# A kernel's last microseconds reordered: logarithm, Newton steps and the residual of the image next to last

## The chip, the core and the metric

The kernel runs on one core of one Trainium2 chip. The metric is device time in microseconds (us), from one execution to the next; the median of several executions is compared.

Engines are named as in the profile: PE is TensorE, PEld its weight loads, DVE is VectorE, ACT is ScalarE, POOL is GpSimd, SP is SyncE, which only issues DMAs here.

## What is computed

The input x holds 32 images of 32 x 32 positions with 128 channels. Two residual blocks follow each other, each behind a group normalization (32 groups of 4 channels, over all positions of an image).

```python
x = x + _L0_conv_ref(_gn(x), L0_conv_accumulators)
x = x + _L1_conv_ref(_gn(x), ..., L1_conv_adj_w, L1_conv_affine_w, L1_conv_affine_b, L1_conv_ln_g, L1_conv_ln_b)
```

The first block is, for each position, a product in the logarithmic domain with that position's 128 x 128 weights. The second block is attention over the 1024 positions of each image, and what follows it on each position is what matters here:

```python
A = jax.nn.softmax(5.0 * (A - max(A)))          # 1024 x 1024 for each image
h = einsum('bnm,bmc->bnc', A, x @ affine_w.T + affine_b)
mu, var = mean(h, channels), var(h, channels)
h = (h - mu) / jnp.sqrt(var + LN_EPS) * ln_g + ln_b
h = jnp.where(h >= 0, h, NEG_SLOPE * h)         # and x + h is the result
```

## The kernel before

Channels lie on the 128 partitions, positions along the free dimension. All 32 images stay in SBUF, in X. After the first block, the program of every engine runs through the attention of the images 0 to 31 in order; each image has two halves of 512 queries, and each half eight tiles of 128 keys. For a tile PE makes logits into one of four PSUM banks (SL[0] to SL[3], lines 1279 to 1289), ACT takes their exponentials (L602, L603), DVE splits these into an upper and a lower part (L926, L928), and PE adds the products with the values into the two PSUM banks OO[0] and OO[1] (lines 1291 to 1303). The instructions of each engine are written out by hand in one fixed order; between engines there are only semaphores. An engine that waits at one instruction holds back all that stand behind it.

The steps that finish an image b are spread over the images after it. ACT copies both halves and their squares out of PSUM (`take_output`, L612 and L613), into `out_of(b)` and `fac_of(b)`, which lie in SBUF. PE forms mean and mean square over the channels; ACT takes a logarithm and an exponential (L622, L628) to have about the inverse root; three steps of DVE (Newton's, L936 to L941) make it exact. The rows of factors and means go to DRAM and come back spread over all partitions (SP, `put_rq` L317 and `load_rq` L329 and L330). Then four steps follow in a chain:

- POOL, `scale_output(b)`: output times factor (L442), minus mean times factor (L444)
- ACT, `affine(b)`: gain and bias (L632)
- DVE, `leaky(b)`: the leaky step (L948)
- POOL, `add_residual(b)`: the sum with x (L450); then SP stores the image, `store(b)` (L337)

The last image is treated in two halves. Its first half goes the same way as the others, at half their width. Its second half has no time for a trip to DRAM: in `closing` PE spreads mean square and mean over all partitions by products with a constant matrix (L1334, into SL[0] and SL[1]), ACT takes logarithm and exponential at full width (L658, L660, into `last_y`), DVE subtracts the mean (L984), makes three Newton steps (L986, L989, L991) and multiplies by the factor (L995). ACT then applies gain and bias (L662), DVE the leaky step (L997) and the sum with x (L1001). The names: `last_out`, `last_sq` and `last_y` are places in SBUF of 128 x 512; B is 32, so that image B - 2 is image 30, the one next to last, and B - 1 is image 31.

Image 30 is finished inside this closing: its `affine` stands in ACT's program ahead of the last half's logarithm, its `leaky` is the first instruction of DVE's closing, and its residual is the last instruction of POOL. SP stores image 30, then the first half of image 31, and last the second half of image 31 (L363). DVE's closing ends with leaky step and sum of image 31's first half (L1004, L1008), which wait for POOL's and ACT's steps on that half.

The places of these steps in the programs of three engines before:

```python
# ACT, from L652                       # DVE, from L982
last_sq  <- Square(OO[1])              leaky(B - 2)
last_out <- Copy(OO[1])                last_out -= SL[1]              # L984
affine(B - 2)                          three Newton steps             # L986 to L991
last_y   <- Ln(SL[0])      # L658      last_sq = last_out * last_y    # L995
last_y   <- Exp(-0.5 ...)  # L660      leaky and sum, second half     # L997, L1001
last_out <- affine(last_sq) # L662     leaky and sum, first half      # L1004, L1008
affine(B - 1)
# POOL, from L467: scale_output(B - 1), add_residual(B - 2)
```

Of the kernel before, what the change touches and what calls it, by code (L numbers as in the profile page):

```python
# [9 lines left out]
ALU = mybir.AluOpType  # L10
# [4 lines left out]
B = 32  # L15
# [49 lines left out]
def build(nc, x, acc, adj_w, aff_w, aff_b, ln_g, ln_b, out, norm_rows, factor_rows):  # L65
    ctx = ExitStack()
    with ctx:
# [176 lines left out]
        def half(e):  # L244
            return slice(e * HW, (e + 1) * HW)
# [7 lines left out]
        def place(b):  # L253
            return b if b < B - AWAY else b - (B - AWAY)
# [32 lines left out]
        @block.sync  # L287
        def _(sp):
            sp.dma_start(adj_sb[:, :], adj_w).then_inc(params_loaded, 16)
            sp.dma_start(aff_sb[:, :], aff_w).then_inc(params_loaded, 16)  # L290
            for t, v in ((bcol, aff_b), (lbc, ln_b), (gcol, ln_g)):
                sp.dma_start(t[:, :], v.rearrange("(c o) -> c o", o=1)).then_inc(params_loaded, 16)
            for i in range(LOADS):
                sp.dma_start(X[:, i * IPL:(i + 1) * IPL, :],  # L294
                             x[:, i * IPL:(i + 1) * IPL, :]).then_inc(image_loaded[i], 16)
            for ch in range(NCH):
                if ch >= WS:
                    sp.wait_ge(products_ready, ch - WS + 1)
                sp.dma_start(Wt[:, ch % WS, :, :], acc[ch, :, :].rearrange("k (i s) -> k i s", s=C))\
                    .then_inc(weights_loaded[ch % WS], 16)  # L300

            def spill(i):
                sp.dma_start(out[B - AWAY + i, :, :], room[i]).then_inc(spilled[i], 16)

            def put_rn(b):
                sp.wait_ge(n2_steps, 3 * (b + 1))
                sp.dma_start(norm_rows[b, :].rearrange("(q n) -> q n", q=Q), n2y[0:P:32, :]).then_inc(n2_kept, 16)

            def load_rn(b):
                sp.wait_ge(n2_kept, 16 * b)  # L310

                sp.wait_ge(nTl_ready, b)
                sp.dma_start(SQ[:, :], norm_rows[b:b + 1, :].broadcast_to([P, NPOS])).then_inc(rn_loaded, 16)

            def put_rq(b):
                sp.wait_ge(q_steps, 4 * (b + 1))
                sp.dma_start(factor_rows[b, :, 0:width(b)].rearrange("t (q n) -> q t n", q=Q), rows_of(b)[0:P:32, :, :])\  # L317
                    .then_inc(q_kept, 16)

            def load_rq(b):  # L320
                sp.wait_ge(q_kept, 16 * (b + 1))
                if b == B - 1:
                    sp.wait_ge(nTl_ready, B)
                elif b:
                    sp.wait_ge(output_centred, b)
                else:
                    sp.wait_ge(stat_steps, 5 * NS)
                loaded = rq_loaded if b < B - 1 else last_rq_loaded
                sp.dma_start(fac_of(b), factor_rows[b, 1:2, 0:width(b)].broadcast_to([P, width(b)])).then_inc(loaded, 16)  # L329
                sp.dma_start(means_of(b), factor_rows[b, 0:1, 0:width(b)].broadcast_to([P, width(b)])).then_inc(loaded, 16)  # L330

            def store(b):
                if b < B - 1:
                    sp.wait_ge(residual_added, b + 1)
                else:
                    sp.wait_ge(last_added, 1)
                sp.dma_start(out[b, :, 0:width(b)], X[:, place(b), 0:width(b)]).then_inc(stored, 16)  # L337

            def bring_back(i):
                sp.dma_start(X[:, i, :], out[B - AWAY + i, :, :]).then_inc(returned, 16)  # L340

            def attention():
                sp.wait_ge(x_added, NCH)
                for i in range(AWAY):
                    spill(i)
                for b in range(-2, B + 2):
                    if b >= 2:
                        store(b - 2)
                    if 1 <= b + 2 < B:
                        put_rn(b + 2)  # L350
                        load_rn(b + 2)
                    if 1 <= b < B:
                        put_rq(b - 1)
                        load_rq(b - 1)
                    if BACK <= b < BACK + AWAY:
                        sp.wait_ge(stored, 16 * (BACK - 1))
                        sp.wait_ge(spilled[b - BACK], 16)
                        bring_back(b - BACK)
                    if b == B - 1:
                        put_rq(b)  # L360
                        load_rq(b)
                sp.wait_ge(last_steps, LAST)
                sp.dma_start(out[B - 1, :, half(1)], X[:, place(B - 1), half(1)]).then_inc(stored, 16)  # L363
                sp.wait_ge(stored, 16 * (B + 1))

            def general():
                with sp.Fori(0, B) as b:
                    sp.wait_ge(g_dve, b * GD + 5)
                    for q in range(Q):
                        sp.dma_start(SQ[:, q * QR:(q + 1) * QR], broadcast(n2y[32 * q:32 * q + 1, :])).then_inc(g_dma, 16)  # L370
                    for e in (0, 1):
                        at = GD_PREP + TT * GD_TILE + e * GD_FIN
                        sp.wait_ge(g_dve, b * GD + (at + GD_FIN))
                        sp.dma_start(out[bass.ds(b, 1), :, half(e)].rearrange("o c n -> (o c) n"),
                                     X[:, bass.ds(b, 1), half(e)].rearrange("c o n -> c (o n)")).then_inc(g_dma, 16)
                sp.wait_ge(g_dma, B * GM)

            sp.wait_ge(flag_ready, 1)
            bounded = sp.value_load(flag[0:1, 0:1], min_val=0, max_val=1)
            with sp.If(bounded == 1):  # L380
                attention()
            with sp.Else():
                general()

        @block.gpsimd
        def _(pool):
# [59 lines left out]
            def add_residual(b):  # L446

                pool.wait_ge(leaky_done, b + 1)
                xv = X[:, place(b), :]
                pool.tensor_tensor(xv, xv, out_of(b), ALU.add).then_inc(residual_added, 1)  # L450

            def attention():
                for e in (0, 1):
                    first_values_lower(e)
                unit_tokens(1)
                for b in range(B):
                    if b + 1 < B:
                        tokens_lower(b + 1)
                    if b >= 2:
                        add_residual(b - 2)  # L460
                    if b + 1 < B:
                        values_lower(b + 1)
                    if b + 2 < B:
                        unit_tokens(b + 2)
                    if b:
                        scale_output(b - 1)
                scale_output(B - 1)  # L467
                add_residual(B - 2)

            pool.wait_ge(flag_ready, 1)  # L470
            bounded = pool.value_load(flag[0:1, 0:1], min_val=0, max_val=1)
# [6 lines left out]
        def _(act):  # L478
# [171 lines left out]
            def closing():  # L650

                act.wait_ge(attended, UN * B)  # L652
                act.activation(last_sq, OO[1], ACT.Square).then_inc(output_taken, 1)
                act.activation(last_out, OO[1], ACT.Copy).then_inc(output_taken, 1)
                affine(B - 2)
                act.wait_ge(last_spread, 1)
                act.wait_ge(nTl_ready, B)
                act.activation(last_y, SL[0], ACT.Ln).then_inc(last_steps, 1)  # L658
                act.wait_ge(last_steps, 1)
                act.activation(last_y, last_y, ACT.Exp, scale=-0.5).then_inc(last_steps, 1)  # L660
                act.wait_ge(last_centred, 2)
                act.activation(last_out, last_sq, ACT.Identity, bias=lbc[:, :], scale=gcol[:, :]).then_inc(affine_done, 1)  # L662
                affine(B - 1)
# [71 lines left out]
        def _(dve):  # L735
# [243 lines left out]
                first_values_full(0)  # L979

            def closing():
                leaky(B - 2)  # L982
                dve.wait_ge(last_spread, 2)
                dve.tensor_tensor(last_out, last_out, SL[1], ALU.subtract).then_inc(last_centred, 1)  # L984
                dve.wait_ge(last_steps, 2)
# [2 lines left out]
                dve.wait_ge(last_steps, 3)  # L988
                dve.tensor_tensor(SL[0], SL[0], last_y, ALU.mult).then_inc(last_steps, 1)  # L989
                dve.wait_ge(last_steps, 4)  # L990
                dve.scalar_tensor_tensor(out=last_y, in0=SL[0], scalar=1.5, in1=last_y, op0=ALU.add, op1=ALU.mult)\  # L991
                    .then_inc(last_steps, 1)
                dve.wait_ge(last_steps, 5)
                dve.wait_ge(last_centred, 1)
                dve.tensor_tensor(last_sq, last_out, last_y, ALU.mult).then_inc(last_centred, 1)  # L995
                dve.wait_ge(affine_done, B)
                dve.scalar_tensor_tensor(out=last_out, in0=last_out, scalar=SLOPE, in1=last_out, op0=ALU.mult,  # L997
                                         op1=ALU.max).then_inc(last_steps, 1)
                dve.wait_ge(last_steps, 6)
                xv = X[:, place(B - 1), half(1)]  # L1000
                dve.tensor_tensor(xv, xv, last_out, ALU.add).then_inc(last_steps, 1)  # L1001

                dve.wait_ge(affine_done, B + 1)
                dve.scalar_tensor_tensor(out=out_of(B - 1), in0=out_of(B - 1), scalar=SLOPE, in1=out_of(B - 1),  # L1004
# [446 lines left out]
```

## Time and profile before

| | us |
|---|---|
| median of 3 runs | 1117.79 |
| lowest, highest | 1117.60, 1118.29 |
| span of the profiled execution | 1118.2 |
| PE busy | 1034.9 (93%) |
| ACT busy | 911.4 (82%) |
| DVE busy | 804.3 (72%) |
| POOL busy | 536.2 (48%) |

The profile holds one execution, and its own time is its span, from the first instruction to the last: 1118.2, or 0.4 above the median and inside the range of the three runs. All times within it count from the span's start. The first block ends at about 230 us, the attention of the 32 images follows, and PE's last product of attention ends at 1100.9. The stretch that the change touches is what comes after that: 17.3 us in which PE only makes the two products of line 1334, and DVE, ACT, POOL and the DMAs finish images 30 and 31.

### The profile page before, as it was taken

The page shows a single profiled execution, that of the slowest core. Times are in us where ns is not written, and L with a number is a line of the kernel's source. Part 1 is how long each engine was busy: PE and PEld are TensorE (multiplying, and loading weights), DVE is VectorE, ACT ScalarE, POOL GpSimd, SP SyncE. Part 2 cuts the span into 40 slices and gives each one's busy share as a digit, 9 for nine tenths or more (in the row PEclk, how much of TensorE's full clock was granted, in tenths as well). Part 3 has the DMA queues.
Part 4 walks back from the last instruction along what each step waited for, and adds up shares of the span by engine and source line. Part 5 has one row for each costly group of instructions (what it writes and reads, how often), then busy time and mean ns, then how long its engine had stood idle before and what let it go on. Part 6 is the DMA issues. An engine that isn't in the chain of part 4 may idle for free.

```text
span 1118.2 us, 19802 instructions
## 1 busy us (share of the span) xinstructions
PE 1034.9 (93%) x7144; PEld 784.9 (70%) x7144; DVE 804.3 (72%) x1385; ACT 911.4 (82%) x1703; POOL 536.2 (48%) x267
## 2 busy tenths in 40 slices
PE   1199999968999999999999999999999999999994
PEld 0055555546887877777777777777777788777772
DVE  7723555578777777777777777777777777777776
ACT  1699999538888888888888888888888888888784
POOL 0044455503355555555555555555555555555543
PEclk9999999969999999999999999999999999999998
DMA  8989999730122222222322222223222222222213
GB/s 358 397 330 403 411 404 406 312 151 19 57 77 77 77 76 77 76 76 76 105 104 96 101 107 96 95 80 100 86 77 77 76 76 76 77 77 77 76 57 115
DMA packets 33421, 159.13 MB, mean 142 GB/s; under 512 B 4268, under 2 KB 4904, under 8 KB 23080
## 3 DMA queue, kind: packets, MB, share of 16 engines
q1 hardware_dynamic: 33320, 157.82, 37.1%
q8 instruction: 59, 0.97, 0.4%
q14 instruction: 42, 0.34, 0.1%
HBM read 136.97 MB, written 20.83 MB: 141 GB/s over the span
## 4 chain that ended last, share of the span: by engine, by line
PE 84%; DMA 7%; DVE 4%; ACT 1%; issue 1%; POOL 1%; SPq 1%; POOLq 0%; ACTq 0%; DVEq 0%
PE PS L1207 22%; PE PS L1208 21%; PE PS L1209 21%; PE PS L1225 5%; DMA Wt<-acc 4%; PE PS L1184 4%; PE PS L1174 4%; PE PS L1219 2%; PE PS L1195 2%; DMA X<-x 2%; DVE st L751 2%; PE PS L1213 2%; DMA NU<-factor_rows 0%; SPq L294 0%; PE PS L1240 0%
## 5 line engine op out<-in xcount | busy, mean ns | idle before, releaser
L928 DVE TENSOR_TENSOR Pl<-PS,Ph 128x512 fp32r<-128x512 f32 x512 | 348.1, 690 | 183.6 <-ACT PS L603 178.7
L602 ACT ACTIVATE Ph<-PS 128x512 fp32r<-128x512 f32 x384 | 235.0, 612 | 94.8 <-PE PS L1209 92.1
L603 ACT ACTIVATE PS<-PS 128x512 f32<-128x512 f32 x512 | 305.7, 611 | 7.9 <-PE PS L1209 7.9
L1207 PE MATMUL PS<-Ph,hh 128*128 128x512 f32 x512 | 206.4, 403 | 0.3 <-DVE Pl L928 0.3
L1208 PE MATMUL PS<-Pl,hh 128*128 128x512 f32 x512 | 200.0, 391 | 0.0
L1207 PE MATMUL PS<-uTh,nTh 128*128 128x512 f32 x512 | 199.9, 390 | 0.0
L1209 PE MATMUL PS<-uTh,nTl 128*128 128x512 f32 x512 | 199.6, 390 | 0.0
L1208 PE MATMUL PS<-uTl,nTh 128*128 128x512 f32 x512 | 199.6, 390 | 0.0
L1209 PE MATMUL PS<-Ph,hl 128*128 128x512 f32 x512 | 199.5, 390 | 0.0
L425 POOL TENSOR_TENSOR hl<-X,hh 128x1024 fp32r<-128x1024 f32 (+1 forms) x33 | 77.2, 2339 | 195.4 <-ACT hh L587 169.1
L408 POOL TENSOR_TENSOR LL<-LL 128x512 f32<-128x512 f32 x64 | 82.6, 1290 | 137.5 <-ACT LL L500 137.5
L1207 PEld LDWEIGHTS PS<-Ph,hh 128*128 128x128 f32 x512 | 96.2, 188 | 46.7 <-issue 25.9
L450 POOL TENSOR_TENSOR X<-X 128x1024 f32<-128x1024 f32 x31 | 74.4, 2400 | 102.0 <-DVE X L948 102.0
L850 DVE TENSOR_TENSOR X<-PS,X 128x512 f32<-128x512 f32 x64 | 44.3, 692 | 95.7 <-PE PS L1195 95.7
L1207 PEld LDWEIGHTS PS<-uTh,nTh 128*128 128x128 f32 x512 | 96.2, 188 | 20.8
L1209 PEld LDWEIGHTS PS<-Ph,hl 128*128 128x128 f32 x512 | 96.1, 188 | 20.5
L1209 PEld LDWEIGHTS PS<-uTh,nTl 128*128 128x128 f32 x512 | 96.1, 188 | 20.5
L1208 PEld LDWEIGHTS PS<-uTl,nTh 128*128 128x128 f32 x512 | 96.1, 188 | 20.3
L1208 PEld LDWEIGHTS PS<-Pl,hh 128*128 128x128 f32 x512 | 96.3, 188 | 17.5
L492 ACT ACTIVATE ET<-X,NB,RS 128x128 f32<-128x128 f32 x256 | 104.3, 483 | 1.7 <-DVE NB L820 1.7
L442 POOL TENSOR_TENSOR X<-X 128x1024 f32<-128x1024 f32 (+1 forms) x32 | 76.8, 2401 | 43.5 <-DMA NU<-factor_rows 42.1
L926 DVE CAST Ph<-PS 128x512 fp32r<-128x512 f32 x128 | 87.4, 683 | 3.0 <-ACT PS L603 3.0
(136 smaller groups left out, 1595.5 us busy)
## 6 DMA issues: line engine op xcount, KB each, us to landing
Wt<-acc SPq DMA_DIRECT2D x64, 1024.0 KB, 7.5
out<-X SPq DMA_DIRECT2D x38, 512.0 KB, 2.6
X<-x SPq DMA_DIRECT2D x16, 1024.0 KB, 19.7
SQ<-norm_rows SPq DMA_DIRECT2D x31, 512.0 KB, 3.7
X<-factor_rows SPq DMA_DIRECT2D x31, 512.0 KB, 4.1
NU<-factor_rows SPq DMA_DIRECT2D x31, 512.0 KB, 5.0
X<-out SPq DMA_DIRECT2D x7, 512.0 KB, 5.8
out<-X SPq DMA_DIRECT2D x2, 256.0 KB, 2.4
```

What stands on the lines that cost most here:

```text
L408: pool.tensor_tensor(LL[:, c % 2, 0, :], LL[:, c % 2, 0, :], LL[:, c % 2, 1, :], ALU.subtract)\
L425: return pool.tensor_tensor(hl_.rearrange("p t c -> p (t c)"), hf_, hh_.rearrange("p t c -> p (t c)").bitcast(F32), ALU.subtract)
L442: pool.tensor_tensor(fac_of(b), out_of(b), fac_of(b), ALU.mult).then_inc(output_weighted, 1)
L450: pool.tensor_tensor(xv, xv, out_of(b), ALU.add).then_inc(residual_added, 1)
L492: act.activation(ET[:, g % 2, b, :], X[:, b, g * GP:(g + 1) * GP], ACT.Exp, bias=NB[:, b:b + 1], scale=RS[:, b:b + 1]).then_inc(exps_ready, 1)
L602: act.activation(Ph[:, g % RING, :], sl, ACT.Exp, scale=SHARP)
L603: act.activation(sl, sl, ACT.Exp, scale=SHARP).then_inc(weights_ready, 1)
L926: dve.tensor_copy(Ph[:, r, :], SL[r]).then_inc(weights_cast, 1)
L928: dve.tensor_tensor(Pl[:, r, :], SL[r], Ph[:, r, :].bitcast(F32), ALU.subtract)\
L1207: pe.matmul(out_, lh, rh, start=start, stop=False)
L1208: pe.matmul(out_, lh, rl, start=False, stop=False)
L1209: return pe.matmul(out_, ll, rh, start=False, stop=stop)
```

## The change

Four things change in the closing, and nothing ahead of it:

- ACT: `affine(B - 2)` moves from ahead of the last half's logarithm to behind its exponential.
- DVE: `leaky(B - 2)` moves from the head of the closing to behind the product with the factor.
- The residual of image B - 2 moves from POOL to DVE, between the second half's sum and the first half's leaky step. It is one `tensor_tensor` of 128 x 1024.
- The third Newton step writes its result to SL[0], in PSUM, instead of `last_y` in SBUF; the product with the factor reads it there.

SP's stores follow: the second half of image 31 is stored first, then image 30, then the first half of image 31.

```diff
@@ SP, attention
-                for b in range(-2, B + 2):
+                for b in range(-2, B):
                     if b >= 2:
                         store(b - 2)
@@
                 sp.wait_ge(last_steps, LAST)
                 sp.dma_start(out[B - 1, :, half(1)], X[:, place(B - 1), half(1)]).then_inc(stored, 16)
+                store(B - 2)
+                store(B - 1)
@@ POOL, attention
                 scale_output(B - 1)
-                add_residual(B - 2)
@@ ACT, closing
                 act.activation(last_out, OO[1], ACT.Copy).then_inc(output_taken, 1)
-                affine(B - 2)
                 act.wait_ge(last_spread, 1)
                 act.wait_ge(nTl_ready, B)
                 act.activation(last_y, SL[0], ACT.Ln).then_inc(last_steps, 1)
                 act.wait_ge(last_steps, 1)
                 act.activation(last_y, last_y, ACT.Exp, scale=-0.5).then_inc(last_steps, 1)
+                affine(B - 2)
                 act.wait_ge(last_centred, 2)
@@ DVE, closing
-                leaky(B - 2)
                 dve.wait_ge(last_spread, 2)
@@
-                dve.scalar_tensor_tensor(out=last_y, in0=SL[0], scalar=1.5, in1=last_y, op0=ALU.add, op1=ALU.mult)\
+                dve.scalar_tensor_tensor(out=SL[0], in0=SL[0], scalar=1.5, in1=last_y, op0=ALU.add, op1=ALU.mult)\
                     .then_inc(last_steps, 1)
                 dve.wait_ge(last_steps, 5)
                 dve.wait_ge(last_centred, 1)
-                dve.tensor_tensor(last_sq, last_out, last_y, ALU.mult).then_inc(last_centred, 1)
+                dve.tensor_tensor(last_sq, last_out, SL[0], ALU.mult).then_inc(last_centred, 1)
+                leaky(B - 2)
                 dve.wait_ge(affine_done, B)
@@
                 dve.tensor_tensor(xv, xv, last_out, ALU.add).then_inc(last_steps, 1)
+
+                dve.wait_ge(leaky_done, B - 1)
+                xv = X[:, place(B - 2), :]
+                dve.tensor_tensor(xv, xv, out_of(B - 2), ALU.add).then_inc(residual_added, 1)
```

## Rows read from the trace of the kernel before

**Rows 1.** The page, busy time of PE over the whole span, with its share:

```profile
PE 1034.9 (93%) x7144; PEld 784.9 (70%) x7144; DVE 804.3 (72%) x1385; ACT 911.4 (82%) x1703; POOL 536.2 (48%) x267
```

**Rows 2.** Busy time by stretch: stretch, length, then each engine; PEclk is granted clock:

```profile
1080.00:1100.90 20.90, 20.90 (x98) 14.99 (x96) 15.13 (x26) 15.80 (x31) 6.76 (x3) 1.00 0.23 77
```

**Rows 3.** The chain that ended last, from 1085 us on: start, us, what:

```profile
1093.38 5.08 DMA NU<-factor_rows
...
1108.58 2.62 DVE X L995
```

**Rows 4.** Line 1334 by itself: engine, count, ns min/median/max, first and last start:

```profile
L1334 PE MATMUL PS<-X,Dm x4: 592/592/696, 1101.6 to 1103.0; 128*128 128x512 f32 x4
```

**Rows 5.** Timeline, PE and ACT after 1101: start, us, engine, line, [idle before <-releaser]:

```profile
1101.59 1.98 PE L1334 MATMUL PS<-X,Dm 128*128 128x512 f32 x4 [0.69 <-ACT X L653]
1102.12 0.19 PEld L1334 LDWEIGHTS PS<-X,Dm 128*128 128x128 f32 x1 [0.24 <-ACT X L654]
1102.55 0.19 PEld L1334 LDWEIGHTS PS<-X,Dm 128*128 128x128 f32 x1 [0.24 <-issue]
1103.38 1.24 ACT L632 ACTIVATE X<-X,lbc,gcol 128x1024 f32<-128x1024 f32 x1 [1.36 <-POOL X L444]
1104.53 0.58 ACT L658 ACTIVATE SQ<-PS 128x512 f32<-128x512 f32 x1
1105.14 0.63 ACT L660 ACTIVATE SQ<-SQ 128x512 f32<-128x512 f32 x1
...
1111.23 0.81 ACT L662 ACTIVATE X<-X,lbc,gcol 128x512 f32<-128x512 f32 x1 [5.46 <-DVE X L995]
```

**Rows 6.** Timeline of DVE from 1100 to the end:

```profile
1104.65 1.23 DVE L948 SCALAR_TENSOR_TENSOR X<-X 128x1024 f32<-128x1024 f32 x1 [4.77 <-ACT X L632]
1105.80 0.68 DVE L984 TENSOR_TENSOR X<-X,PS 128x512 f32<-128x512 f32 x1
1106.39 0.69 DVE L986 SCALAR_TENSOR_TENSOR PS<-PS,SQ 128x512 f32<-128x512 f32 x1
1107.12 0.70 DVE L989 TENSOR_TENSOR PS<-PS,SQ 128x512 f32<-128x512 f32 x1
1107.86 0.69 DVE L991 SCALAR_TENSOR_TENSOR SQ<-PS,SQ 128x512 f32<-128x512 f32 x1
1108.58 2.62 DVE L995 TENSOR_TENSOR X<-X,SQ 128x512 f32<-128x512 f32 x1
1112.08 0.69 DVE L997 SCALAR_TENSOR_TENSOR X<-X 128x512 f32<-128x512 f32 x1 [0.88 <-ACT X L662]
1112.80 0.69 DVE L1001 TENSOR_TENSOR X<-X 128x512 f32<-128x512 f32 x1
1113.41 0.68 DVE L1004 SCALAR_TENSOR_TENSOR X<-X 128x512 f32<-128x512 f32 x1
1114.13 0.69 DVE L1008 TENSOR_TENSOR X<-X 128x512 f32<-128x512 f32 x1
```

**Rows 7.** Timeline of POOL from 1101 to the end:

```profile
1101.00 2.34 POOL L444 TENSOR_TENSOR X<-X,NU 128x1024 f32<-128x1024 f32 x1
1104.69 2.32 POOL L442 TENSOR_TENSOR X<-X 128x512 f32<-128x512 f32 x1 [1.34 <-DMA SQ<-factor_rows]
1107.09 1.27 POOL L444 TENSOR_TENSOR X<-X,SQ 128x512 f32<-128x512 f32 x1
1108.31 2.34 POOL L450 TENSOR_TENSOR X<-X 128x1024 f32<-128x1024 f32 x1
```

**Rows 8.** POOL by line and shape, a half-width product elsewhere: busy us, mean ns:

```profile
L425 POOL TENSOR_TENSOR hl<-X,hh 128x512 fp32r<-128x512 f32 x2 | 2.6, 1280 | 26.2 <-ACT hh L592 26.2
```

**Rows 9.** SP's last issues, and the landing time of the 256 KB stores:

```profile
1110.67 4.52 SPq L337 DMA_DIRECT2D out<-X  x2
1115.24 0.67 SPq L363 DMA_DIRECT2D out<-X  x1
...
out<-X SPq DMA_DIRECT2D x2, 256.0 KB, 2.4
```

**Rows 10.** Waits put down to "issue": us in total, times, longest:

```profile
PEld PS L1213 <- issue: 13.3, 30, 3.1
PEld PS L1150 <- issue: 5.2, 1, 5.2
```

## The prediction, made before the changed kernel was run

> **What bounds the kernel now.** I read the page first: PE is busy 93% of the span [rows 1], and in the 20.9 us up to 1100.90 it is busy without a gap, at full granted clock [rows 2]. Up to there no instruction of the change has run and the order ahead of it is untouched, so I take those 1100.90 us as given. The question is the end, and there the chain of waits is the view to read. It doesn't follow PE: it comes from the trip of image 30's rows through DRAM [rows 3], goes over POOL's two steps and ACT's gain and bias for image 30, then along DVE to the last instruction.
>
> Next come the timelines of the single engines. DVE idles 4.77 us until ACT's L632 for image 30 has ended, and starts at 1104.65 [rows 6]; from then on it is almost never free. ACT waits 1.36 us for POOL before that L632, although what the last half's logarithm (L658) needs is ready earlier: the logarithm stands behind it in program order and runs at 1104.53 [rows 5]. Then one row stands out, L995: a 128 x 512 product that takes 2.62, where nine other steps on DVE of that width, or twice it, take 0.68 to 0.70 or 1.23 [rows 6]. It starts at 1108.58, while POOL adds image 30's residual from 1108.31 to 1110.65 (L450) [rows 7], and ends at 1111.20, which is 0.55 behind POOL's end. So DVE stood until POOL had finished. ACT (L662) and DVE's last four steps can only follow. So two things make the end late: the last half's chain starts behind image 30's, and it is held up for 1.93 us (2.62 less 0.69) by image 30's residual.
>
> **What holds whom on DVE and POOL.** L986 and L989, which read one operand from PSUM, take 0.69 and 0.70 beside a busy POOL; L995 reads both from SBUF and is held. The other way round: POOL's half-width L442 takes 2.32 [rows 7], where a half-width product takes 1.28 [rows 8]; it began 0.04 after DVE's L948, which has both operands in SBUF and ends at 1105.88. So the one that comes first has its time, and the other starts about when it is done. The Trainium skill says so too ("SBUF — State Buffer", section "Who interferes with whom": a VectorE instruction with two SBUF inputs contends with a GpSimd instruction that reads SBUF, the second one blocked in full; with one such input at most it doesn't). By it the factor in PSUM frees L995 from POOL, but the leaky step that follows it, with two SBUF inputs, is open to the same hold.
>
> **The change part by part, as a new timeline.** I move the rows of before to their new places, keeping the distance from start to start that two neighbours have in the trace.
>
> *PE and ACT.* L1334 is two products of two pieces each, 0.59 a piece [rows 4]. The third and fourth load their weights at 1102.12 and 1102.55 [rows 5], each while the piece before runs; so pieces follow at 0.43, the second starts at 1102.12 and ends at 1102.71, and the last ends at 1103.57 (1101.59 + 1.98). The logarithm can start at 1102.75, with the 0.04 that a wait takes elsewhere. L660 starts 0.61 later, as now, at 1103.36, and ends at 1103.99; it was 1105.77. L632 of image 30 goes behind it, from about 1103.9 to 1105.1. POOL has freed it at 1103.34 (1101.00 + 2.34) [rows 7], so it waits for nothing. What is queued behind it on ACT is L662, not due before 1107.1: the move costs nothing; the cover is 2 us, and without it L662 would be late one for one.
>
> *DVE up to the factor.* L984 waits for the second product only: 1103.61 instead of 1105.80. The distances to L986, L989, L991 and L995 are 0.59, 0.73, 0.74 and 0.72 [rows 6], so L995 starts at 1106.39. L986 needs L660's end, 1103.99, and starts at 1104.20: no wait. L991 now writes PSUM, as L986 and L989 do at the same price; L995 now reads PSUM, as L984 does in 0.68. POOL meanwhile has both its halves of image 31, from 1104.69: 1.28 each, the first no longer held by L948, 0.08 between them, so until 1107.3. L995 takes 0.68 and ends at 1107.07. It was 1111.20: 4.13 earlier, 2.19 of it from the earlier start and 1.94 from the hold.
>
> *DVE after it.* Leaky of image 30 is next, at 1107.00, while POOL's second half still runs for 0.3. Not held it would end at 1108.22 (1.22 long). Held, it ends about 1.08 after POOL (0.55 for L995 of half the width, plus 0.53 for another 512 elements, which is L948 less L984's width): 1108.39. I take the hold, 0.17. L662 runs beside it from 1107.10 to 1107.91, so L997 doesn't wait for ACT, as it does now (0.88). Where the leaky step goes it costs 1.15 on the path, which is what it cost ahead of L984; it was partly hidden there behind the wait for L660. L997 starts at 1108.32; L1001 0.72 later, at 1109.04; the new residual 0.61 after that, at 1109.65. No row shows a sum of 1024 columns from SBUF on DVE alone; L1001 and L997 cost the same at 512, so I take L948's 1.23 for it, 1.15 from start to start, with ends 1.1 and 1.4 (twice 0.69). L1004 starts at 1110.80, and its input has been ready since about 1108.7 (POOL's 1107.3, then 0.8 on ACT behind L662). L1008 follows at 1111.52 and ends at 1112.21. It was 1114.82: 2.61 earlier. So of 4.13 gained at the factor, 1.5 goes back, because image 30's leaky step and its residual now lie on DVE's path. What is late next is DVE itself, busy from 1103.6 to the end.
>
> *POOL* loses L450, 2.34, and ends at 1107.3; nobody waits for it then.
>
> *SP and the tail.* Now L1008 releases the store of image 31's first half, and behind it the second half's store goes out at 1115.24 [rows 9]: 0.42 after L1008's end, though its data was ready at 1113.49. Landing takes 2.4 [rows 9], so 1117.7, and the span ends 0.5 later. After, the second half goes out at about 1109.8 and image 30 at 1110.9, each on its own, and only the first half's store follows L1008, at 1112.24. It lands at 1114.6 and the span ends at 1115.0 to 1115.1. Image 30's 512 KB precede it by 1.3 on the same queue; as the two halves now share their time too, I leave 2.4, with 2.0 and 2.9 as ends. The tail is 0.4 to 0.5 shorter than before.
>
> Sum: 2.6 at DVE's end and 0.5 in the tail, 3.1 of 1118.2, so 1115.1 for the profiled execution. That one lies 0.4 above the median; from the median, 1117.79 less 3.1 is **1114.7**.
>
> **Rivals.**
>
> 1. *POOL's hold moves to the leaky step.* If POOL's first half takes the 2.32 that its row shows, or its rows land a microsecond later, L444 runs as before from 1107.09 to 1108.36, just ahead of DVE's leaky step. That then ends at 1109.44 rather than 1108.39, 1.05 later, and the end with it: 1115.75. For it: L948 and L444 would meet within 0.1 us. Against: the 2.32 is explained by L948, which is gone from there. Were DVE first, POOL would wait instead, and L1004's input would still be in time.
>
> 2. *The statistics come later than PE's rows say.* Ends of products are modelled. What before proves is only that the first was there by 1104.53 (L658) and the second by 1105.80 (L984). If these were the true times, DVE would start no earlier: L984 at 1105.80, L991 as before, L995 ends at 1109.26, and with the steps behind it (1.15 and 1.15 for image 30, 0.72, 0.61, 0.72 and 0.69) L1008 ends at about 1114.2. With the tail that is 1.1 less than now: 1116.7. Against: product and ACT's read follow closely wherever ACT waits for PE.
>
> 3. *Slower: a load of code on DVE's path.* DVE's closing gets longer and its instructions lie elsewhere. If the sequencer ran dry once after 1103.6, DVE would stand. Such idle time is put down to "issue"; the longest in the steady part is 3.1, on PE, and 5.2 at PE's first product [rows 10]. It decides from 3.1 on; at 5.2 the time is 1117.79 - 3.1 + 5.2 = 1119.9. Against: between DVE's rows there is nothing over 0.05 that no releaser explains.
>
> 4. *The factor in PSUM does nothing.* With L450 gone, only the last 0.9 of POOL's L444 meets L995; from SBUF, L995 would end at 1107.86, and the leaky step would then go free. That is part of the forecast, not a time of its own: PSUM is worth 0.5 to 0.6 here, the removal of L450 the rest of 1.94.
>
> **How the numbers follow.** Forecast 0.75 (1114.7, by itself 1114.0 to 1115.4); rival 1 0.12 (1115.75); rival 2 0.09 (1116.7); rival 3 0.04 (1119.9). Low end: leaky not held (0.17) and a landing of 2.0 (0.4) give 1114.1, less 0.2 for the spread of the runs: 1113.9. High end: rival 1 with 0.3 for the dearer residual: 1116.05, so 1116.1; what is left out is rivals 2 and 3, 0.13. A measurement of this kernel can tell 0.2% from no change, 2.24 us, so faster means under 1115.55. Rival 1 lies on that line, a third of it below: faster 0.79, same 0.17, slower 0.04.
>
> **What would show it.** L658 at about 1102.8 and L984 at 1103.6 (else rival 2); L995 at 0.7, with POOL's L442 near 1.3; leaky of image 30 ending by 1108.4 (1109.4: rival 1); L1008 2.6 earlier; the span's end 2.8 behind L1008 instead of 3.4. A span above 1116.5 would refute the timeline; an idle DVE after 1103.6 would show where.

## The result, and the profile after

| | before | after |
|---|---|---|
| median, us | 1119.71 (20 runs) | 1117.47 (20 runs) |
| lowest, highest | 1117.60, 1125.65 | 1115.40, 1121.31 |
| ratio of the times, 95% interval | | 0.9979 (0.9969 to 0.9988) |
| span of the profiled execution | 1118.2 | 1115.6 |

The change makes the kernel 0.21% faster, 2.24 us from median to median. The forecast was 3.1 us less, at 1114.7, with 1113.9 to 1116.1 as range: the sign was right, the forecast gain lies inside the interval (1.3 to 3.5 us), and the absolute time is 1.4 us above the range's end. The ratio in the table is not exactly that of the two medians, which is 0.9980.

The same views as before, of the changed kernel. First PE and ACT after the last product of attention, which ends 0.69 ahead of line 1339, at 1100.67 (start, us, engine, line, then what the engine was idle for); these rows answer to [rows 5]:

```profile
1101.36 1.98 PE L1339 MATMUL PS<-X,Dm 128*128 128x512 f32 x4 [0.69 <-ACT X L654]
...
1102.52 0.60 ACT L658 ACTIVATE SQ<-PS 128x512 f32<-128x512 f32 x1 [0.73 <-PE PS L1339]
1103.15 0.63 ACT L660 ACTIVATE SQ<-SQ 128x512 f32<-128x512 f32 x1
1103.68 1.22 ACT L633 ACTIVATE X<-X,lbc,gcol 128x1024 f32<-128x1024 f32 x1
1106.90 0.81 ACT L663 ACTIVATE X<-X,lbc,gcol 128x512 f32<-128x512 f32 x1 [1.99 <-DVE X L995]
```

Then DVE to its end, which answers to [rows 6]; L949 is image 30's leaky step, L1006 its residual:

```profile
1103.38 0.69 DVE L984 TENSOR_TENSOR X<-X,PS 128x512 f32<-128x512 f32 x1 [3.73 <-PE PS L1339]
1103.98 0.69 DVE L986 SCALAR_TENSOR_TENSOR PS<-PS,SQ 128x512 f32<-128x512 f32 x1
1104.71 0.70 DVE L989 TENSOR_TENSOR PS<-PS,SQ 128x512 f32<-128x512 f32 x1
1105.44 0.70 DVE L991 SCALAR_TENSOR_TENSOR PS<-PS,SQ 128x512 f32<-128x512 f32 x1
1106.17 0.69 DVE L995 TENSOR_TENSOR X<-X,PS 128x512 f32<-128x512 f32 x1
1106.78 1.69 DVE L949 SCALAR_TENSOR_TENSOR X<-X 128x1024 f32<-128x1024 f32 x1
1108.39 0.68 DVE L998 SCALAR_TENSOR_TENSOR X<-X 128x512 f32<-128x512 f32 x1
1109.11 0.69 DVE L1002 TENSOR_TENSOR X<-X 128x512 f32<-128x512 f32 x1
1109.71 1.22 DVE L1006 TENSOR_TENSOR X<-X 128x1024 f32<-128x1024 f32 x1
1110.85 0.69 DVE L1009 SCALAR_TENSOR_TENSOR X<-X 128x512 f32<-128x512 f32 x1
1111.57 0.69 DVE L1013 TENSOR_TENSOR X<-X 128x512 f32<-128x512 f32 x1
```

And POOL's two half-width steps of image 31, and SP's last issues, which answer to [rows 7, 9]:

```profile
1104.78 1.26 POOL L444 TENSOR_TENSOR X<-X 128x512 f32<-128x512 f32 x1 [2.13 <-DMA SQ<-factor_rows]
1106.12 1.26 POOL L446 TENSOR_TENSOR X<-X,SQ 128x512 f32<-128x512 f32 x1
...
1109.82 0.34 SPq L363 DMA_DIRECT2D out<-X  x1
1110.96 1.67 SPq L337 DMA_DIRECT2D out<-X  x2
```

DVE is no longer started by ACT's L632 but by PE's product, and from 1103.38 on it has no idle time. L995 takes 0.69 instead of 2.62. One step is longer than its work: L949, 1.69 instead of 1.23, ends at 1108.47, 1.09 behind POOL's L446 (1107.38).

The measure for everything that follows is the closing: from the end of PE's last attention product (the start of the products of line 1334, 1339 or their like, less the 0.69 of the idle time that every profile shows before them) to the span's end. It leaves out all that happens ahead of the change. Of before it is 1118.2 - 1100.90 = 17.3 us, of after 1115.6 - 1100.67 = 14.9 us: 2.3 or 2.4 less, and the medians lie 2.24 apart. A view gives the span to 0.1, so the closing, and the last column of the table below, are good to 0.1.

### The profile page after: what moved, and what is told of

Its sections match the earlier page's. It is cut to its first block, busy times and chain, and to the rows that moved or that the text cites. A ratio compares the mean times of both kernels' runs of the same rounds, so it can differ in the third digit from the quotient of the medians.

```text
span 1115.6 us, 19802 instructions
## 1 busy us (share of the span) xinstructions
PE 1035.7 (93%) x7144; PEld 784.4 (70%) x7144; DVE 803.4 (72%) x1386; ACT 911.5 (82%) x1703; POOL 533.1 (48%) x266
## 4 chain that ended last, share of the span: by engine, by line
PE 86%; DMA 6%; DVE 4%; ACT 1%; issue 1%; POOL 1%; SPq 1%; POOLq 0%; ACTq 0%; DVEq 0%
PE PS L1212 22%; PE PS L1213 22%; PE PS L1214 22%; PE PS L1230 5%; PE PS L1189 5%; PE PS L1179 4%; DMA Wt<-acc 3%; PE PS L1200 2%; PE PS L1224 2%; DMA X<-x 2%; DVE st L752 2%; PE PS L1218 2%; SPq L294 0%; PE PS L1245 0%; ACT ET L493 0%
## 5 line engine op out<-in xcount | busy, mean ns | idle before, releaser
L452 POOL TENSOR_TENSOR X<-X 128x1024 f32<-128x1024 f32 x30 | 72.1, 2404 | 103.3 <-DVE X L949 103.3
```

## The experiments

The kernels differ from before or after only in the closing. The theory under test is that POOL and DVE hold each other where POOL reads SBUF and DVE reads two operands from SBUF, so that each part of the change frees DVE at another point; the rivals stand with each run. Line numbers shift by a few from kernel to kernel; L995, the product with the factor, is L994, L996 or L998 in some. One table for all, in us:

| kernel | PE's last attention product ends | factor product (L995) | DVE's end, from there | closing | DVE's end to span's end |
|---|---|---|---|---|---|
| before | 1100.90 | 2.62 | 13.92 | 17.3 | 3.4 |
| before, again | 1102.58 | 2.61 | 13.80 | 17.1 | 3.3 |
| factor in PSUM alone | 1100.32 | 0.69 | 12.09 | 15.5 | 3.4 |
| residual on DVE alone | 1102.21 | 0.69 | 12.99 | 16.4 | 3.4 |
| order alone | 1103.33 | 1.41 | 12.72 | 15.9 | 3.1 |
| after, factor in SBUF | 1103.42 | 1.51 | 11.94 | 15.3 | 3.3 |
| after | 1100.67 | 0.69 | 11.59 | 14.9 | 3.3 |
| after, again | 1100.98 | 0.69 | 11.51 | 14.9 | 3.4 |
| after, without image 30's store | 1101.46 | 0.69 | 11.28 | 14.0 | 2.8 |
| residual and store first | 1103.16 | 0.69 | 11.25 | 14.2 | 3.0 |
| residual and store first, again | 1100.70 | 0.69 | 11.26 | 14.3 | 3.0 |

**The factor in PSUM alone.**

```diff
-                dve.scalar_tensor_tensor(out=last_y, in0=SL[0], scalar=1.5, in1=last_y, op0=ALU.add, op1=ALU.mult)\
+                dve.scalar_tensor_tensor(out=SL[0], in0=SL[0], scalar=1.5, in1=last_y, op0=ALU.add, op1=ALU.mult)\
...
-                dve.tensor_tensor(last_sq, last_out, last_y, ALU.mult).then_inc(last_centred, 1)
+                dve.tensor_tensor(last_sq, last_out, SL[0], ALU.mult).then_inc(last_centred, 1)
```

> The kernel before with one edit: the third Newton step writes PSUM and the product with the factor reads it there. Counted from the end of PE's last attention product, DVE ended at 13.9 us before and the span at 17.3; the changed kernel has 11.6 and 14.9. Theory (POOL's residual of image 30 holds whatever DVE instruction has two SBUF inputs): L995 takes 0.7 instead of 2.6, but the hold moves to L997, whose inputs are both in SBUF and which is due at 9.3 while POOL runs until 9.75; L997 takes about 1.05 instead of 0.69. DVE ends at 12.3 to 12.4, the span at 15.7. Rival (L995 was late for another reason than the port): L995 stays at 2.6 and the span at 17.3.

Measured: DVE's end 12.1, closing 15.5. In its timeline the hold is gone from L995 and stands, smaller, on the next step with two SBUF inputs:

```profile
1103.81 1.23 DVE L948 SCALAR_TENSOR_TENSOR X<-X 128x1024 f32<-128x1024 f32 x1 [4.51 <-ACT X L632]
...
1107.75 0.69 DVE L995 TENSOR_TENSOR X<-X,PS 128x512 f32<-128x512 f32 x1
1109.32 1.04 DVE L997 SCALAR_TENSOR_TENSOR X<-X 128x512 f32<-128x512 f32 x1 [0.88 <-ACT X L662]
...
1104.44 1.73 POOL L442 TENSOR_TENSOR X<-X 128x512 f32<-128x512 f32 x1 [1.93 <-DMA SQ<-factor_rows]
...
1107.47 2.34 POOL L450 TENSOR_TENSOR X<-X 128x1024 f32<-128x1024 f32 x1
```

L995 runs wholly beside POOL's L450 and takes 0.69; L997 ends at 1110.36, 0.55 behind POOL's end at 1109.81, as L995 did in before. The rival falls. Two lines bring 1.8 us of the closing by themselves. POOL's L442 meets the hold the other way round: it began while L948 ran and took 1.73, where its like takes 1.26 in the changed kernel.

**The residual on DVE alone.** POOL's last instruction goes, DVE gets the sum of image 30 behind L1001, and the stores take the new order; these parts of the diff are the ones shown above.

> The kernel before with image 30's residual on DVE and the stores in the new order; order on ACT, place of the leaky step and factor in SBUF as before. Theory: with POOL idle from about 7.5 us (counted from the end of PE's last attention product) L995 takes 0.69 though both its inputs lie in SBUF; L997 waits for ACT's L662 for 0.9; the new residual costs 1.15. DVE ends at 13.1 to 13.2 instead of 13.9, the span at 16.5. Rival (an SBUF factor is slow in itself): L995 2.6, DVE at 15.

Measured: DVE's end 13.0, closing 16.4. The product with the factor still reads both operands from SBUF and takes 0.69, because POOL stopped at 1109.51, before it begins:

```profile
1109.74 0.69 DVE L996 TENSOR_TENSOR X<-X,SQ 128x512 f32<-128x512 f32 x1
...
1108.24 1.27 POOL L446 TENSOR_TENSOR X<-X,SQ 128x512 f32<-128x512 f32 x1
```

So an operand in SBUF costs nothing in itself here; POOL's running beside it does.

**The order alone.** `affine(B - 2)` on ACT and `leaky(B - 2)` on DVE move as in the diff above; POOL keeps the residual, the factor stays in SBUF.

> The kernel before with the order alone: ACT's affine of image 30 behind the last half's exponential, DVE's leaky step of image 30 behind the product with the factor. The residual stays on POOL, the factor in SBUF. Theory: L984 starts at 2.7 us (counted from the end of PE's last attention product) instead of 4.9; L995 is held by POOL's half-width steps until about 6.4 to 6.7 and takes 1.4 to 1.8; POOL's residual then meets L997 or L1001, one of which takes over 2. DVE ends at 12.5 to 13.2, the span at 15.9 to 16.6. Rival (the order brings all of it): DVE at 11.6, the span at 14.9.

Measured: DVE's end 12.7, closing 15.9, inside the first theory's figures. DVE starts 2.71 after PE's last product, as in the changed kernel, but the hold now falls on three instructions, L994, L450 and L1001:

```profile
1108.83 1.41 DVE L994 TENSOR_TENSOR X<-X,SQ 128x512 f32<-128x512 f32 x1
1111.30 0.68 DVE L997 SCALAR_TENSOR_TENSOR X<-X 128x512 f32<-128x512 f32 x1
1111.46 2.72 POOL L450 TENSOR_TENSOR X<-X 128x1024 f32<-128x1024 f32 x1 [1.76 <-DVE X L948]
1112.01 2.71 DVE L1001 TENSOR_TENSOR X<-X 128x512 f32<-128x512 f32 x1
```

POOL's residual comes 0.16 after L997 has begun and is 0.38 longer than its usual 2.34: it waits for DVE. Then L1001 waits for POOL (1114.18) and ends 0.54 later. The one that comes first is done first, both ways, in four lines. The Trainium skill has this rule ("SBUF — State Buffer", section "Who interferes with whom"); these rows agree with it.

**The changed kernel with the factor in SBUF.** The first experiment's edit, undone in the changed kernel.

> The changed kernel with the factor back in SBUF. Theory: L995 is held until POOL's second half-width step ends, takes about 1.7 instead of 0.69; the leaky step behind it then goes free, 1.22 instead of 1.69. DVE ends 0.6 later than in the changed kernel, at 12.2 instead of 11.6 from the end of PE's last attention product, the span at 15.5 instead of 14.9. Rival (with POOL's residual gone the place of the factor doesn't matter): no change, 14.9.

Measured: L995 takes 1.51 and the leaky step behind it 1.21; DVE's end 11.94, 0.35 later than after and not 0.6, closing 15.3.

```profile
1108.92 1.51 DVE L995 TENSOR_TENSOR X<-X,SQ 128x512 f32<-128x512 f32 x1
1110.35 1.21 DVE L949 SCALAR_TENSOR_TENSOR X<-X 128x1024 f32<-128x1024 f32 x1
...
1107.28 1.27 POOL L444 TENSOR_TENSOR X<-X 128x512 f32<-128x512 f32 x1 [1.61 <-DMA SQ<-factor_rows]
1108.62 1.26 POOL L446 TENSOR_TENSOR X<-X,SQ 128x512 f32<-128x512 f32 x1
```

The direction is the theory's. L995 ends 0.55 behind POOL's end (1109.88), so its size depends on when POOL's two half-width steps run: they began 3.86 after PE's last product here and 4.11 in the profile of after. An estimate for POOL at 4.11 moves L995 and all behind it by those 0.25, and the difference is 0.6. The next run's kernel, with the factor in PSUM and POOL at 3.80, bears this out: its DVE end is 0.66 earlier than here, 0.06 of it by POOL.

**Without image 30's store.** The changed kernel, with the store of image 30 left out; SP's last wait counts one store less.

```diff
-                store(B - 2)
                 store(B - 1)
-                sp.wait_ge(stored, 16 * (B + 1))
+                sp.wait_ge(stored, 16 * B)
```

> The changed kernel without image 30's store; the rest, image 30's residual too, is as it was. This leaves image 30 out of the output. The forecast had the tail (from DVE's last end to the span's end) 0.4 to 0.5 shorter than before's 3.4, and it is 3.3. Theory: the 512 KB of image 30, issued 1.3 us ahead of the last store, still take the DMA engines when that store's turn comes. Without them the last store lands in 2.0 us, as the lone 256 KB store does in the changed kernel, and the tail is 2.3 to 2.5; from the end of PE's last attention product to the span's end 13.9 to 14.1 instead of 14.9. Rival (a last store has this landing in any case): tail 3.3, 14.9.

Measured: closing 14.0, as the theory said, but a third of the gain has another reason. The tail is 2.8, not 2.3 to 2.5; DVE ended 0.3 earlier (POOL's steps began 3.80 after PE's last product and held the leaky step less, 1.37). The landing of the last store, of 256 KB, from the views of DMAs in that store's stretch, first of after and then of this kernel:

```profile
out<-X SPq DMA_DIRECT2D x1, 256.0 KB, 2.9
```

```profile
out<-X SPq DMA_DIRECT2D x1, 256.0 KB, 2.3
```

So image 30's 512 KB ahead of it cost the last store 0.6 us. They are not the whole difference to the 2.0 in which the first 256 KB store, of image 31's second half, lands in both kernels; where the other 0.3 comes from stays open.

**Before, again.** No edit.

> The kernel before, unchanged, for another profile. Two theories on why the forecast's absolute time was too low while the closing came nearly as forecast. First: a time is the span plus 1.7 to 1.9 us that the span doesn't show, and what differs from one execution to the next lies ahead of PE's last attention product (1100.3 to 1103.4 in the five other profiles); then the closing is 17.3 us here too, within 0.3, whatever the time. Rival: the closing itself spreads by a microsecond or more, so that its length in one profile says little.

Measured: closing 17.1, L995 2.61, DVE's end 13.80, though this execution took 1121.54 and its span 1119.7. The first theory holds: the closing repeats within 0.2, and the time is the span plus 1.84. Where executions differ is ahead of the closing: PE's last product ends between 1100.3 and 1103.4 in the table. The two profiles of before are 1.7 apart there, and most of that arises in one place. The stretch from 258.7 to 261.9 us, first of before and then of this profile (PEclk is the third number from the end):

```profile
258.70:261.90 3.20, 2.78 (x18) 1.99 (x19) 3.16 (x8) 0.50 (x2) 0.00 (x0) 1.00 0.00 0
```

```profile
258.70:261.90 3.20, 3.05 (x13) 1.89 (x14) 3.17 (x9) 0.00 (x0) 0.00 (x0) 0.50 0.00 0
```

Before has the upper level of granted clock there (2.4 GHz), this profile the lower one (1.2). The same instruction of ACT just ahead of that place and behind it, first in before and then here:

```profile
256.39 0.59 ACT L602 ACTIVATE Ph<-PS 128x512 fp32r<-128x512 f32 x1
265.02 0.60 ACT L602 ACTIVATE Ph<-PS 128x512 fp32r<-128x512 f32 x1
```

```profile
256.12 0.59 ACT L602 ACTIVATE Ph<-PS 128x512 fp32r<-128x512 f32 x1
265.98 0.60 ACT L602 ACTIVATE Ph<-PS 128x512 fp32r<-128x512 f32 x1
```

This profile is 0.27 ahead before the place and 0.96 behind after it, so 1.2 us go there. Why the clock fell here and not in before isn't shown: PE had stood for DVE in both just before, 2.5 us here and 2.7 there. The other 0.7 comes later, at the full clock in both, and stays open. Nor are all late profiles explained so: the first run of the kernel described next has a mean granted clock of 0.82 from 222 to 260, the highest of all the profiles, and ends PE's last product at 1103.16. The change touches nothing there.

**Residual and store first: a version that uses both findings.**

```diff
                 affine(B - 2)
+                act.activation(affine_copy, fac_of(B - 2), ACT.Identity, bias=lbc[:, :], scale=gcol[:, :]).then_inc(affine_done, 1)
...
-                leaky(B - 2)
+                dve.wait_ge(affine_done, B)
+                dve.scalar_tensor_tensor(out=out_of(B - 2), in0=affine_copy, scalar=SLOPE, in1=out_of(B - 2),
+                                         op0=ALU.mult, op1=ALU.max).then_inc(leaky_done, 1)
+                dve.wait_ge(leaky_done, B - 1)
+                xv = X[:, place(B - 2), :]
+                dve.tensor_tensor(xv, xv, out_of(B - 2), ALU.add).then_inc(residual_added, 1)
...
```

`affine_copy` is the pair of PSUM banks OO[0] and OO[1]. The residual goes from its later place, and SP stores image 30 first.

> The changed kernel with two more edits. ACT writes image 30's gain-and-bias result twice, to SBUF and to PSUM, and the leaky step reads one input from each; image 30's residual and its store come directly behind its leaky step, ahead of the second half's steps. Theory (two SBUF inputs are what POOL holds, and the last store is late behind image 30's 512 KB): the leaky step takes 1.22 instead of 1.69, DVE ends at 11.1 from the end of PE's last attention product instead of 11.6, the store of image 30 goes out 1.8 us earlier and the tail is 2.4 instead of 3.3; together 13.5 instead of 14.9, and 3.7 us (0.33%) under the kernel before. Rival (ACT's second copy or the order delays L663's part): DVE at 11.6 or later, and over 14.5 in all.

Measured: 1117.50 (12 runs) beside 1121.80 of before (17 runs), ratio 0.9965 (0.9951 to 0.9979); closing 14.2, DVE's end 11.25. The medians are 4.3 apart, more than the 2.9 to 3.1 that the closing lost; the interval, 2.4 to 5.5 us, holds both.

```profile
1109.28 1.22 DVE L1000 SCALAR_TENSOR_TENSOR X<-PS,X 128x1024 f32<-128x1024 f32 x1
1110.53 1.23 DVE L1004 TENSOR_TENSOR X<-X 128x1024 f32<-128x1024 f32 x1
...
1108.45 1.27 POOL L448 TENSOR_TENSOR X<-X,SQ 128x512 f32<-128x512 f32 x1
```

The leaky step with one operand from PSUM begins while POOL still runs (until 1109.72) and takes 1.22. The closing is 0.7 shorter than after's and not 1.4: the residual waits for the leaky step just ahead of it, so they follow at 1.25 and not 1.15, and the tail is 3.0, with the last store landing in 2.5, though image 30's store went out 2.7 ahead of it. The store between the two, of image 31's second half, went out 1.3 behind image 30's (the last row is from the view of DMAs in that store's stretch):

```profile
1111.79 0.34 SPq L339 DMA_DIRECT2D out<-X  x1
...
1113.11 0.35 SPq L366 DMA_DIRECT2D out<-X  x1
...
out<-X SPq DMA_DIRECT2D x1, 256.0 KB, 2.0
```

It landed in 2.0 all the same, as a first store does. So 512 KB issued 1.3 ahead don't delay every store that follows them; what made the last store of the changed kernel late beyond that distance stays open.

**After and this version, again,** on one chip with before.

> The changed kernel once more, timed beside the kernel before on the same chip. Theory (the gain is what the closing lost, 17.1 to 17.3 less 14.9, and the rest of a time's spread has nothing to do with the change): closing 14.9 within 0.3, DVE's end at 11.3 to 11.6 according to where POOL's half-width steps fall; 2.2 to 2.4 us or 0.20% under the kernel before, within an interval of some 0.1% to either side. Rival (the changed program also shifts the work ahead of the closing): a difference from before of under 1 or over 3.5 us while the closing stays at 14.9.

> The kernel of e7_residual_first once more, beside the changed kernel and the kernel before on one chip. Theory: closing 14.2, 0.7 us shorter than the changed kernel's; about 2.9 to 3.0 us or 0.26% under the kernel before. Rival (its lead over the changed kernel in the other run's ratio is chance): no shorter than the changed kernel's closing.

Measured: after 1118.23 (12 runs) to before's 1119.37 (23 runs), ratio 0.9982 (0.9966 to 0.9998), closing 14.9. The medians are only 1.1 apart, the ratio makes it 2.0, and the interval, 0.2 to 3.8 us, holds the 2.2 of the closing but is too wide to confirm it. The version above 1116.79 (12 runs), ratio 0.9974 (0.9957 to 0.9990), closing 14.3. Both closings repeat within 0.1. By them the version leads the changed kernel by 0.6 to 0.7 us; the intervals of the times overlap, so the times alone don't show it.

## Why the prediction was right on most of the closing and wrong on the time

**What bounds the end: right.** Both causes named are shown by removal: the start behind image 30's chain (the order alone brings L984 from 4.90 to 2.71 after PE's last product) and the hold of L995 by POOL's residual (gone with the PSUM operand alone, and gone with the residual alone).

**DVE up to the factor: right to hundredths.** L658 was forecast 1.85 after PE's last product, and is; L984 2.71, and is; L995's end 6.17, measured 6.19. PE's modelled ends were good enough here, which settles rival 2: it would have had L984 at 4.90 after PE's last product.

**Leaky of image 30: the mechanism right, the size short.** The forecast had it held by 0.17, ending 1.08 behind POOL's second half. It ended 1.09 behind it, but POOL was later: its steps began 4.11 after PE's last product (1104.78) and not 3.79 [rows 7], since the rows landed in 3.7 and not 3.4 us, so the hold was 0.47. The profiles spread from 3.76 to 4.12 here; one profile's value was taken as fixed. Rival 1 is this mechanism at its worst, L949's end at 8.5; it ended at 7.80, so a part of rival 1, its later rows, did come.

**The residual on DVE: right.** 1.14 from start to start, 1.15 forecast. DVE's end came 2.33 earlier by the first two profiles, 2.61 forecast; the difference is the hold.

**The tail: wrong.** The forecast had it 0.4 to 0.5 shorter, since only one store follows L1008, and took 2.4 for its landing, with 2.9 as the upper end. It was 2.9. The step that failed is "I leave 2.4", by which image 30's store, 1.3 ahead, was taken to be out of the way: without it the landing is 2.3. In before the 512 KB went out 4.2 ahead of the two last stores [rows 9] and had landed 1.5 before the first of them went out. The new order of stores brought one store less at the end and put the largest one close to the last, and the two cancel: the tail is the same within 0.1.

**The sum.** 3.1 forecast; the closing lost 2.3 to 2.4. The two terms above are the difference: 0.3 of hold, 0.5 of tail. The parts overlap as rival 4 said: alone they bring 1.8, 0.9 and 1.4 us of the closing, 4.1 together, since each removes part of the same hold.

**The absolute time: wrong, and the reason that the range missed.** The step that failed is the starting point, "from the median, 1117.79 less 3.1". As gains, the range goes from 1.7 to 3.9 us, and the measured 2.24 lies inside; the starting point was 1.92 too low, since the median of 20 runs of before is 1119.71. The three runs lay low: of the 20, 4 are at 1118.3 or below, and three of these 4 are the ones that the prediction had. If nothing but chance set the runs apart, that would happen in under 1 of 100 cases; what set them apart isn't shown. A sign was there, and the prediction read past it: "That one lies 0.4 above the median" takes the span for the execution's time, as the section on the profile before does ("its own time is its span"). In the runs that have both, a time is the span plus 1.7 to 1.85 (after: 1117.45 and 1115.6), so by that the profiled execution of before, whose own time is not on record, took about 1120.0, 2.2 above the median of three. From 1120.0, 3.1 less would have been 1116.9; with the closing's 2.3, 1117.7. The range gave the spread of the runs 0.2 us at its low end and nothing at its high end, for a kernel whose 20 runs spread by 8 us; the three, within 0.7 of each other, didn't show that.

**Rivals 3 and 4.** No load of code shows: DVE has no idle time after 1103.38. The factor in PSUM was said to be worth 0.5 to 0.6 with the residual gone; as the two profiles stand it is worth 0.35, and 0.6 with POOL's steps at the same time, so rival 4's figure holds.

## What to carry to other kernels

A hold between two engines moves to the next instruction that is open to it when one instruction is freed: list every later instruction with the same operands against the other engine's timeline, and let a copy in PSUM, written by an engine with time to spare, take the operand of the one that meets it. When stores are reordered, weigh what is still in flight ahead of the last one, not only how many come last; how much it costs has to be measured, as the same distance cost one store 0.6 and another nothing. A stretch measured from a fixed event in the profile repeats within 0.1 to 0.2 us where the whole times spread by several; predict the gain from the stretch, and say of the absolute time how few runs it stands on.

## What the runs showed of the hardware

A sum, leaky step or product on DVE that reads 512 columns twice from SBUF and has to wait for POOL ends 0.54 to 0.55 behind POOL's end in before, in the PSUM experiment, with the factor back in SBUF and in the experiment on the order; of 1024 columns, 1.08 or 1.09. Each of these is the step's own length alone (0.69 or 1.22) less some 0.14. POOL's steps stretch in the same way when DVE is first: L450 takes 2.72 instead of 2.34, and the half-width L442, 1.26 or 1.27 elsewhere, takes 1.73, 1.88, 1.96 and 2.32 when it begins 0.63, 0.47, 0.39 and 0.04 after DVE's 1.23 us long L948 (the PSUM experiment, before again, the residual alone, before), which is the rest of L948 less 0.14 or 0.15 each time.

Of the 256 KB stores of the closing, image 31's second half landed in 2.0 as the first one and also 1.3 us behind 512 KB; its first half as the last one landed in 2.3 with nothing in flight, 2.5 with 512 KB issued 2.7 us ahead, and 2.9 with 512 KB issued 1.3 us ahead. In the second profile of before, a granted clock at the lower level from 258.7 to 261.9 us went with a loss of 1.2 us against the first.
